# Two transformer layers on one core: rows kept in order of position, one loop behind the second attention, a pipelined end

**Profiler page.** The page is one execution under the profiler, slowest core; times in us unless marked ns, Lnnn a source line. Parts: engine busy times, 40 slices in busy tenths (PEclk is TensorE's granted clock), DMA queues, the critical chain, the costliest instruction groups (busy, mean ns, idle before and its releaser), DMA issues.

```text
span 1303.1 us, 23477 instructions
## 1 busy us (share of the span) xinstructions
PE 1093.6 (84%) x7200; PEld 904.7 (69%) x7200; DVE 683.4 (52%) x1607; ACT 403.5 (31%) x824; POOL 343.5 (26%) x256
## 2 busy tenths in 40 slices
PE   5589979896299999999999949979999997756654
PEld 4368867775188888888888845558788886555433
DVE  0375637766544444444444448855665654625546
ACT  0245555652022221222222214433544442313100
POOL 0000001221464162456050037053443332212101
PEclk8789989996599999999999979988989887956877
DMA  6411144320431330330300025301100110334442
GB/s 228 137 41 48 48 141 144 98 89 26 155 132 55 126 126 29 126 126 26 125 30 29 21 69 173 98 22 30 32 24 25 29 32 17 113 97 149 142 129 71
DMA packets 68920, 109.44 MB, mean 84 GB/s; under 512 B 10757, under 2 KB 53861, under 8 KB 66509
## 3 DMA queue, kind: packets, MB, share of 16 engines
q1 hardware_dynamic: 40448, 52.11, 12.9%
q0 software_dynamic: 5904, 34.61, 7.4%
q10 hardware_dynamic: 22493, 21.71, 5.0%
HBM read 76.93 MB, written 32.74 MB: 84 GB/s over the span
## 4 chain that ended last, share of the span: by engine, by line
PE 67%; DVE 14%; issue 6%; DMA 5%; ACT 4%; ACTq 1%; POOL 1%; SPq 1%; DVEq 1%; POOLq 0%; PEld 0%; PEldq 0%
PE psum L1715 18%; PE psum L1730 9%; PE psum L1571 6%; PE psum L1851 5%; PE psum L1828 4%; PE psum L1803 4%; PE psum L1723 3%; PE psum L1635 2%; DMA work<-in_patches 2%; PE psum L1538 2%; PE psum L1841 1%; PE psum L1853 1%; DVE work L1311 1%; PE psum L1552 1%; PE psum L1875 1%
## 5 line engine op out<-in xcount | busy, mean ns | idle before, releaser
L1219 DVE TENSOR_TENSOR work<-work,psum 128x512 f32<-128x512 f32 x86 | 59.3, 689 | 221.3 <-ACT work L726 221.3
L1715 PE MATMUL psum<-w_high,xT_high 128*128 x344 | 139.5, 406 | 1.1 <-DVE xT_low L1213 1.1
L1715 PE MATMUL psum<-w_high,xT_low 128*128 x344 | 135.7, 394 | 0.0
L1715 PE MATMUL psum<-w_low,xT_high 128*128 x344 | 135.7, 394 | 0.0
L726 ACT ACTIVATE work<-psum 128x512 f32<-128x512 f32 x86 | 51.5, 599 | 208.2 <-PE psum L1715 208.2
L1730 PE MATMUL psum<-w_high,hidT_high 128*128 x344 | 103.9, 302 | 0.6 <-DVE hidT_low L1226 0.6
L1730 PE MATMUL psum<-w_low,hidT_high 128*128 x344 | 96.8, 282 | 0.0
L1730 PE MATMUL psum<-w_high,hidT_low 128*128 x344 | 96.8, 281 | 0.0
L516 POOL TENSOR_TENSOR w_low<-big,w_high 128x6144 fp32r<-128x6144 f32 x7 | 94.2, 13462 | 0.6
L1828 PE MATMUL psum<-wexp,work 128*128 128x282 f32 x256 | 86.5, 468 | 4.9 <-POOL wexp L542 4.9
L514 POOL CAST w_high<-big 128x6144 fp32r<-128x6144 f32 x7 | 37.3, 5323 | 190.3 <-PE psum L1730 179.5
(11 more groups left out here) (287 smaller groups left out, 2376.6 us busy)
## 6 DMA issues: line engine op xcount, KB each, us to landing
big<-in_w_gu POOLq DMA_DIRECT2D x7, 2048.0 KB, 8.5
work<-v_scratch SPq DMA_DIRECT2D x32, 256.0 KB
big<-in_w_down POOLq DMA_DIRECT2D x7, 1024.0 KB, 11.2
work<-slot_in_scratch SPq DMA_DIRECT2D x43, 128.0 KB, 2.0
slot_out_scratch<-work ACTq DMA_DIRECT2D x43, 128.0 KB, 1.7
v_scratch<-work SPq DMA_DIRECT2D x18, 256.0 KB, 2.0
work<-in_rope SPq DMA_DIRECT2D x18, 192.0 KB, 2.4
work<-in_patches SPq DMA_DIRECT2D x8, 384.0 KB, 4.4
```

Source lines behind the costliest of these rows:

```text
L1219: nc.vector.tensor_tensor(hid[:, s, :], sil[:, s, :], psum[:, 2 * s + 1, :], ALU.mult).then_inc(S("hid_ready"), 1)
L1715: m = nc.tensor.matmul(psum[:, 2 * half + a, :], f32r(x_[:, s, k, :]), f32r(w_[:, ds(at + k * 2 * F + a * F + half * 512, 512)]), start=(k ...
```

**Timings so far.**

| what | value |
|---|---|
| median of 3 runs | 1292.67 us (1292.54 to 1309.09) |
| the profiled execution: its time, its span | 1304.97 us, 1303.1 us |
| mean granted clock of TensorE | 0.890 of 2.4 GHz |
| busy: TensorE, VectorE, ScalarE, GpSimd | 84%, 52%, 31%, 26% of the span |
| chain of waits: TensorE, VectorE, DMA, "issue" | 67%, 14%, 5%, 6% |
| moved by DMA | 109.44 MB, 84 GB/s |

**Reference program.**

```
h = concat(tokens(x), txt)                       # 16 images x 141 positions x 256
h = h + attn0(layernorm(h))                      # 8 heads of 64, cosine similarity
h = h + moe(layernorm(h))                        # 8 experts, the best 2 of each row
h = h + attn1(layernorm(h))                      # 16 heads of 16, rotary positions
h = h + ffn1(layernorm(h))                       # per position: routed heads
```

```
x  = layernorm(h)
p  = softmax(x @ Wg)                             # 16 heads
i  = argmax over the 16 images of p, per position and head
q, k, v = projections of x[i]
a  = softmax over positions of (q . k) / 8
y  = x + scatter_add(i, (a * v) @ Wo + bo)
out = h + layernorm(y) * ln_g + ln_b
```

**Change tried.** Rows are put in order of position once, and earlier. While the experts run, SP stores `h` and a small table (each row's slots and gates, joined as `tok`) to DRAM, and from slot tile 10 on reads them back tile by tile in order of position, two DMAs beside each token load. From the combination of expert outputs on, every tile holds 8 positions of 16 images. The rotary table is permuted to match.

In the second attention an image's columns are then every sixteenth column of `qkT1`, 64 bytes apart: GpSimd's builds and TensorE's `scores_rest` read with that step, and GpSimd starts them, and the clearing of `vraw` ahead of them, after the last tile. Loads of values and stores of outputs by image step through DRAM.

Behind it one loop does output product, residual, norm (in pairs, on ScalarE), transpose and router for all tiles. Attention output is loaded in four DMAs of 2, 4, 6 and 6 tiles. The normalized rows stay in SBUF in `x3`, which the gather and the end read; the trips of rows and residual to DRAM are gone, and so are the copies at L1399, L562 and L574. GpSimd still adds the final bias to `h` by groups.

The head pairs are written out, with products two pairs ahead, scores in two PSUM banks, and VectorE's work of three pairs interleaved. The end is written like the norm: pairs of tiles, root and norm on ScalarE, gain on VectorE, the residual added on GpSimd, stores from SP.

```diff
                 sp.dma_start(xsl[:, s, :], xs_d[ds(row, P), :]).then_inc(S(f"xsl_ld{s}"), 16)
+                if j == 4:
+                    sp.wait_ge(S("dve_did"), DID["moe_tok_ready"])
+                    sp.dma_start(tok_d.rearrange("(t p) c -> p t c", p=P), tok[:, :, :]).then_inc(S("h2_st"), 16)
+                if 4 <= j < 4 + GROUPS:
...
+                    sp.dma_start(h2_d.rearrange("(t p) d -> p t d", p=P)[:, rows, :], h[:, rows, :]).then_inc(S("h2_st"), 16)
+                if j == 10:
+                    sp.wait_ge(S("h2_st"), 16 * (GROUPS + 1))
+                if 10 <= j < 10 + TILES:
+                    t = j - 10
+                    sp.dma_start(h[:, t, :], by_position(h2_d, D)[t * GB:(t + 1) * GB, :, :]).then_inc(S("h2_ld"), 16)
+                    sp.dma_start(tok[:, t, :], by_position(tok_d, 4)[t * GB:(t + 1) * GB, :, :]).then_inc(S("h2_ld"), 16)
...
+        def image_columns(x, c, lo, hi, b):
+            return x.rearrange("p c (n i) -> p c n i", i=IMAGES)[:, c, lo:hi, ds(b, 1)].rearrange("p n o -> p (n o)")
...
-            pool.wait_ge(S("qkT1_ready"), 5)
-            nc.gpsimd.memset(vraw, 0.0).then_inc(S("vraw_zero"), 1)
+            pool.wait_ge(S("qkT1_ready"), TILES + 2)
+            nc.gpsimd.memset(vraw, 0.0).then_inc(S("pool_did"), 1)
...
-                        nc.gpsimd.tensor_tensor(kblk[:, s, g, :, :], qkT1[:, 2 + g, ds(b * SEQ, SEQ)].unsqueeze(1).to_broadcast([P, HG, SEQ]),
+                        nc.gpsimd.tensor_tensor(kblk[:, s, g, :, :], image_columns(qkT1, 2 + g, 0, SEQ, b).unsqueeze(1).to_broadcast([P, HG, SEQ]),
...
-                    m = nc.tensor.matmul(psum[0:RQ, 7, g * SEQ:(g + 1) * SEQ], qblk[:, s, g, :], qkT1[:, 2 + g, ds(b * SEQ, SEQ)], start=True, stop=True)
+                    m = nc.tensor.matmul(psum[0:RQ, 7, g * SEQ:(g + 1) * SEQ], qblk[:, s, g, :], image_columns(qkT1, 2 + g, 0, SEQ, b), start=True, stop=True)
...
+            for n, (lo, hi) in enumerate(A1_CHUNKS):
+                sp.dma_start(a1T_in[:, lo:hi, :], ao1_d[lo * P:hi * P, :].rearrange("(t p) d -> p t d", p=P)).then_inc(S(f"aT_ld{n}"), 16)
...
+            a1T_tile(0)
+            for t in range(TILES + 5):
+                if t + 1 < TILES:
+                    a1T_tile(t + 1)
+                if t < TILES:
+                    o1_tile(t)
+                if 0 <= t - 4 < TILES:
+                    x3T_tile(t - 4)
+                if t >= 5:
+                    router_tile(t - 5)
...
+            keep_a1T(0)
+            for t in range(TILES + 4):
+                if t + 1 < TILES:
+                    keep_a1T(t + 1)
+                if t % 2 == 0 and 2 <= t <= TILES:
+                    root4((t - 2) // 2)
+                if 0 <= t - 2 < TILES:
+                    norm3(t - 2)
+                if t >= 4:
+                    keep_x3T(t - 4)
...
+            qkvf_pair(0)
+            qkvf_pair(1)
+            for p_ in range(PAIRS):
+                pe.wait_ge(S("kf_ready"), p_ + 1)
+                nc.tensor.matmul(psum[:, 2 + p_ % 2, 0:SEQ], blockones, kf, start=True, stop=True).then_inc(S("attf_ps"), 1)
+                if p_:
+                    heads_out(p_ - 1)
+                if p_ + 2 < PAIRS:
+                    qkvf_pair(p_ + 2)
+            heads_out(PAIRS - 1)
...
+            for t in range(TILES):
+                if t >= GT:
+                    pe.wait_ge(S("y_read"), t - GT + 1)
+                nc.tensor.matmul(psum[:, t % GT, 0:D], ident, x3[:, t, :], start=True, stop=False)
...
+            root5(0)
+            for p_ in range(1, TILES // 2):
+                root5(p_)
+                norm5(p_ - 1)
+            norm5(TILES // 2 - 1)
...
+            for t in range(TILES):
+                pool.wait_ge(S("o1_ready"), t + 1)
+                nc.gpsimd.tensor_tensor(o1[:, t % GT, :], o1[:, t % GT, :], h[:, t, :], ALU.add).then_inc(S("out_ready"), 1)
```

497 lines of the change are left out of this document (219 added, 278 removed).

**After the run.** The edit saved 3.3% of the run time.

The changed kernel takes 1250.56 us (median of 4 runs, 1245.36 to 1265.92). Beside it in the same comparison the kernel before took 1300.72 (4 runs, 1292.54 to 1309.09). The ratio is 0.9666 with a 95% interval of 0.9623 to 0.9709: faster, by some 43 us of 1292.67. The forecast was 1259.2 in a range of 1244 to 1285. Runs that the chip disturbed are left out of the ratio.

The account below looks back on a forecast made before the run. TensorE was taken to bound the second attention, and hand-overs the stages behind it, the router being full at 1.2 GHz. Terms summed to -33.5 us, from the median 1292.67 to 1259.2; range 1244 to 1285.

Parts of the forecast that it names:

- 1 reorder: Experts' stage: 40 more DMAs on SP cost 0; 36 us if each delayed token load were uncovered.
- Part 2: Second attention's start: GpSimd begins after the last tile (+1.5) and builds from stepped columns (+1.8); +3.3 us.
- Part 3: Second attention: TensorE's four stepped matmul instructions cost 0.32 us more per image, all on the full engine; +5.1 us.
- Part 4: Output product, norm and router in one loop: 1.97 us per tile, ending at 1150.3 instead of 1177.14; -26.8 us.
- 5 routing, gather: Routing and gather: chain unchanged, ScalarE's 36 stepped copies stay the pace; 0.
- Part 6: Head pairs: new order covers the exponential, weight loads come next; 4.1 instead of 5.14 us per turn; -6.5 us.
- Part 7: End: work in pairs of tiles at 2.65 us per pair, 29.6 instead of 38.2 us; -8.6 us.
- Rival A: New loop runs at 1.2 GHz, as the router stage did: part 4 gives +2, total 1288 us; chance 0.09.
- The weights as the next bound: Head pairs, within part 6: 384 KB weight loads of 3.7 us limit turns to 3.9 us each; 4.1 taken.

**Why the prediction came out as it did.**

The time lay in the range, 8.6 us under the forecast, and the case was the forecast's own: no rival decided. That the sum came so near is luck in part, since its errors have both signs. The terms, against the traces of before and after:

| part | forecast | measured | |
|---|---|---|---|
| 1 reorder | 0 | 0 | shown by leaving it out |
| 2 start | +3.3 | +2.8 | 7.07 against 4.26, from the last copy |
| 3 TensorE's step | +5.1 | 0 | given back in the wait behind it |
| 4 loop | -26.8 | -24.0 | 45.9 against 69.9 |
| 5 routing, gather | 0 | -0.7 | |
| 6 head pairs | -6.5 | -10.2 | 38.1 against 48.3, to the load of the last stage |
| 7 end | -8.6 | -8.9 | 36.7 against 45.6 |
| sum | -33.5 | -41.0 | -43 by the ratio |

Part 2 held term by term: 0.96 for the wait for the last tile and 0.5 for the fill (1.5 taken for the two), 1.35 for the step (1.8 taken). The step costs GpSimd (2639 - 2074)/1128 = 0.50 ns per element, against 0.66 from VectorE's row: the borrowed row was near. The rule of the Trainium skill named there ("GPSIMD Engine Reference", section 7) would have made a product half as long again; the trace shows 27% more, and the measurement decides.

Part 3 is the step that failed: "all on the full engine". The cost was real and even larger (0.48 us per image instead of 0.32), but a stage that is 95% busy still has its waits in fixed places, and this one stood right before such a wait, some 0.8 us per image (12.3 over the stage, against 7.8 now). The row was in the trace of before; I read the stage's share and not what stands behind the instruction:

```profile
L1867 PE MATMUL psum<-const,wexp 104*128 104x104 f32 (+1 forms) x64 | 9.9, 281 | 12.6 <-ACT wexp L820 12.3
```

The second attention's own -2.8 is the clock.

Part 4 had the turn right (3.89 us per pair of tiles against 2 x 1.97), but on the wrong engine: the 1.97 was ScalarE's, which waits 1.48 us per pair instead of the 0.6 counted and is busy for 61% of the loop's middle, while TensorE, given 1.95 beside it, is busy for 95%. That the two came out level was luck. The part missed 2.8 us around the turn: two stalls of 1.3 behind GpSimd's additions, which the prediction never looked at because they were there before as well, and a tail at a lower clock (0.69). The forecast gave the gain to the trips and hand-overs, and the router's higher clock stood only inside its bound for TensorE: all but the merging gives 11, merging, with the clock that it keeps, 13. Rival A was thus the right worry with the wrong sign: it is the router by itself that runs at 0.5.

Part 6 was under by 3.7, and its mechanism was wrong: with two weight buffers the order of VectorE and TensorE gains nothing (3.69 in the old, 3.81 in the new). The exponential came late for the two store issues in front of it on ScalarE, which the change moved behind it and which the prediction didn't list; what the written-out code adds to that is not measured by itself. The weights as the next bound were right: 3.81 against the 3.9 worked out. They are also what hid the order's own worth, 3.69 - 3.27 = 0.42 us per turn without them.

Part 7 came out by errors that met. In the prediction's own measure, first statistics (1215.69) to the last store's issue (1241.09), the end takes 25.4 us, 4.2 less than the 29.6 forecast: the turn is 1.96 instead of 2.65, since gaps of 0.16 were added that belong to the loop of before, and only the start and the tail are longer than counted (7.8 instead of 5.7), the tail also because VectorE and GpSimd shut each other out. But behind that issue come 6.7 us instead of 2.7: GpSimd, which now has the last additions, ends the execution 4 us after the last store has landed.

**What to carry to other kernels.**

A cost on a full engine counts only up to the next fixed wait on it: look for what stands behind the lengthened instruction, before multiplying by the number of turns. When a late instruction is to be explained, read its own engine's queue first, DMA issues included. Where VectorE multiplies or adds two tiles that both lie in SBUF, keep long GpSimd instructions out of that stretch, and put small matrix products beside large ones instead of into a pass of their own. Look at what each engine does last, too: work given to GpSimd at the very end brought its closing 7.4 us behind it (what another engine would take for these additions was not tried).

**What was not expected of the hardware.**

A VectorE product of two columns took 1.47 instead of 0.16 us, to the end of a GpSimd addition of 3.44, and the end's products of 256 columns 0.75 instead of 0.37 beside GpSimd's additions. TensorE's stepped read of 141 columns (64 bytes apart) took 1.12 us for four instructions against 0.64 side by side, 418 against 323 ns in the mean, and GpSimd's 2639 against 2074 ns. GpSimd's closing instruction ended 7.36 us after its last piece of work in all fourteen traces; before, other work hid that, and in the changed kernel it ends the execution. And one and the same stage of 1376 matrix instructions took from 232.3 to 246.3 us at granted clocks of 0.93 to 0.87, at 13.4 us per image wherever the clock was full.
